# Macaron layer (FFN, linear attention, FFN): Sync queue order, LayerNorm of the fourth block, residual per block, whole W_r and W_v

## What was changed

The Sync queue sends the transposes of the next tile at the start of a position, and reloads three xr blocks behind them (in attention ahead of them), in place of one behind each store. The fourth block's statistics are taken after the last V product, and it is normalized at the start of the next position. The product of gate and V is added to the residual once per block of 1024 channels (two V groups). W_r and W_v of the first FFN come whole, TensorE takes R and V groups of tile 0 in plain order, and ScalarE mixes tile 1 only after tile 0's eight tanh. The half loads of the attention weights come one position later. In attention, ScalarE does half of the affine, the first block's output is finished ahead of it in a sequence's first tile, and ahead of the second FFN ScalarE starts mixing among its copies of QK.

```diff
-        for g in half_order(p):
-            if p == 0 and g < 2:
-                t.wait_ge(d_fv[g], 16)
+        for g in range(8):
             pe_xw(t, ("V", p, g), w["v"], g, kaT)
     def pe_attn(t, p):
         if a == 0:
             t.wait_ge(d_w["w_g"], 32)
             t.wait_ge(d_w["w_k"], 32)
-        t.wait_ge(v_xa, 8 * a + 8)
+        t.wait_ge(v_xa, 4 * a + 4)
+        t.wait_ge(act_xa, 4 * a + 4)
         for jc in range(8):
             pe_wx(t, ("G", p, jc), wa["g"], jc, xa)
...
             load_xp(sy, q)
         for p in range(NPOS):
             n, m = p + 1, p + 2
+            if is_attn(p):
+                for b in range(3):
+                    load_xr(sy, 4 * p + b)
             if n < NPOS and prepared_at(n) == p:
                 for b in range(4):
                     load_xp(sy, 4 * n + b)
             if n < NPOS:
                 for b in range(4):
                     transpose_block(sy, n, b)
+                if prepared_at(n) < p:
+                    load_xp(sy, 4 * n + 3)
+            if p and not is_attn(p):
+                for b in range(3):
+                    load_xr(sy, 4 * p + b)
             if m < NPOS and prepared_at(m) == p:
                 for b in range(3):
                     load_xp(sy, 4 * m + b)
                 if is_attn(p):
                     banks.evacuated(sy, ("AV", p, 2 * b + 1))
                 else:
-                    last = max(tuple(half_order(p)).index(2 * b + h) for h in range(2))
-                    sy.wait_ge(vy.sem, 8 * ffn_no(p) + last + 1)
+                    sy.wait_ge(vy.sem, 4 * ffn_no(p) + b + 1)
                 sy.dma_start(out=target(p)[rows(p, b), :], in_=xr[q % NXR][:]).then_inc(d_st[q % NXR], 16)
-                if q + NXR < 4 * NPOS:
-                    load_xr(sy, q + NXR)
-                if b == 1 and m < NPOS and prepared_at(m) == p:
-                    load_xp(sy, 4 * m + 3)
+                if b == 1:
+                    load_xr(sy, 4 * p + 3)
         for s in range(NXR):
             sy.wait_ge(d_st[s], 16 * len(range(s, 4 * NPOS, NXR)))
...
                         in_=W["w_fk"].rearrange("p (c d) -> p c d", c=8)[:, 2 * i:2 * i + 2, :]
                         ).then_inc(d_w0[i], 16)
         pool_rstd(g, 0, 1, 4)
-        for h in range(2):
-            load_w_columns(g, "w_fr", wf1["r"], h, d_fr[h])
-        for h in range(2):
-            load_w_columns(g, "w_fv", wf1["v"], h, d_fv[h])
+        load_w(g, "w_fr", wf1["r"], d_w["w_fr"])
+        load_w(g, "w_fv", wf1["v"], d_w["w_fv"])
         g.dma_start(out=brep[:], in_=BVR).then_inc(d_brep, 16)
-        for p in range(NPOS - 1):
-            pool_rstd(g, p + 1)
-            if p < 4:
-                load_w_half(g, ("w_g", "w_k", "w_q", "w_v")[p], 0)
-            elif p < 8:
-                load_w_half(g, ("w_g", "w_k", "w_q", "w_v")[p - 4], 1)
-            if p == 2 * NT - 1:
-                for name, last in (("w_fk", ("K", p, 7)), ("w_fr", ("K", p, 7)), ("w_fv", ("Q", p, 7))):
+        for n in range(1, NPOS):
+            pool_rstd(g, n)
+            for i in {2: (0,), 3: (1,), 4: (2,), 5: (3, 4), 6: (5,), 7: (6,), 8: (7,)}.get(n, ()):
+                load_w_half(g, ("w_g", "w_k", "w_q", "w_v")[i // 2], i % 2)
+            if n == 2 * NT:
+                for name, last in (("w_fk", ("K", n - 1, 7)), ("w_fr", ("K", n - 1, 7)),
+                                   ("w_fv", ("Q", n - 1, 7))):
                     banks.wait(g, last)
                     load_w(g, name, wf2[name[3:]], d_w2[name])
...
         s.activation(out=u32[:, m % 2, :], in_=xT[:, cc, X0 - 1:X0 - 1 + TT], func=AF.Identity,
                      scale=om[:, cc:cc + 1]).then_inc(act_u, 1)
+    def act_affine(s, n):
+        s.wait_ge(d_xT, 64 * n)
+        for cc in range(4, 8):
+            x = xT[:, cc, X0:X0 + TT]
+            s.activation(out=x, in_=x, func=AF.Identity, scale=gcol[:, cc:cc + 1],
+                         bias=bcol[:, cc:cc + 1]).then_inc(act_xa, 1)
+
     def act_ffn(s, p):
         f, n = ffn_no(p), p + 1
         mixes = n < NPOS and not is_attn(n)
             banks.evacuated(s, ("K", p, jc))
             s.activation(out=kaT[:, jc, :], in_=rl32[:, jc % 2, :], func=AF.Square,
                          scale=0.5).then_inc(act_ka, 1)
-        for i, g in enumerate(half_order(p)):
+        for g in range(8):
             if f % NT:
                 banks.evacuated(s, ("V", p - 1, g))
             ps = banks.wait(s, ("R", p, g))
             op = s.activation(out=th[:, g, :], in_=ps[:], func=AF.Tanh, scale=0.5)
             banks.release(op, ("R", p, g))
-            if mixes and 2 <= i < 6:
-                act_mix(s, n, 2 * (i - 2))
-                act_mix(s, n, 2 * (i - 2) + 1)
+            if mixes and prepared_at(n) < p and 2 <= g < 6:
+                act_mix(s, n, 2 * (g - 2))
+                act_mix(s, n, 2 * (g - 2) + 1)
         if mixes:
-            for i in range(8, 16):
+            for i in range(8 if prepared_at(n) < p else 0, 16):
                 act_mix(s, n, i)
+        elif n < NPOS:
+            act_affine(s, n)
     def act_attn(s, p):
         a, n = p - NT, p + 1
             ps = banks.wait(s, ("QK", p, j))
             op = s.copy(out=aT[:, j, :], in_=ps[:])
             banks.release(op, ("QK", p, j))
-        if not is_attn(n):
-            s.wait_ge(v_qt, 8 * a + 8)
-            for i in range(16):
+            if not is_attn(n) and 4 <= j < 8:
+                act_mix(s, n, 2 * (j - 4))
+                act_mix(s, n, 2 * (j - 4) + 1)
+        if is_attn(n):
+            act_affine(s, n)
+        else:
+            for i in range(8, 16):
                 act_mix(s, n, i)
...
     def v_affine(v, n):
         v.wait_ge(d_xT, 64 * n)
-        for cc in range(8):
+        for cc in range(4):
             x = xT[:, cc, X0:X0 + TT]
             v.tensor_scalar(out=x, in0=x, scalar1=gcol[:, cc:cc + 1], scalar2=bcol[:, cc:cc + 1],
                             op0=ALU.mult, op1=ALU.add).then_inc(v_xa, 1)
             for step in range(4):
                 v_prep(v, n, step)
         if later:
-            for b in range(3):
-                v_stats(v, m, b)
+            v_stats(v, m, 0)
+        if n < NPOS and prepared_at(n) < p:
+            v_normalize(v, n, 3)
+        if later:
+            v_stats(v, m, 1)
+            v_stats(v, m, 2)
         if mixes:
             banks.wait(v, ("K", p, 7))
             for i in range(8):
             for b in range(3):
                 v_normalize(v, m, b)
         if mixes:
-            banks.wait(v, ("R", p, half_order(p)[7]))
-        for i, g in enumerate(half_order(p)):
-            b, h = divmod(g, 2)
+            banks.wait(v, ("R", p, 7))
+        for b in range(4):
             q = 4 * p + b
-            banks.evacuated(v, ("R", p, g))
-            ps = banks.wait(v, ("V", p, g))
-            op = v.scalar_tensor_tensor(out=prod[:, i % 2, :], in0=th[:, g, :], scalar=1.0, in1=ps[:],
-                                        op0=ALU.add, op1=ALU.mult)
-            banks.release(op, ("V", p, g))
-            if mixes:
-                v_mixing(v, n, 8 + i)
-            banks.evacuated(v, ("V", p, g))
-            if h == 0:
-                v.wait_ge(d_xr[q % NXR], 16 * (q // NXR + 1))
-            y = xr[q % NXR][:, h * 512:(h + 1) * 512]
-            op = v.tensor_tensor(out=y, in0=prod[:, i % 2, :], in1=y, op=ALU.add)
+            for h in range(2):
+                g = 2 * b + h
+                banks.evacuated(v, ("R", p, g))
+                ps = banks.wait(v, ("V", p, g))
+                op = v.scalar_tensor_tensor(out=prod[:, h, :], in0=th[:, g, :], scalar=1.0, in1=ps[:],
+                                            op0=ALU.add, op1=ALU.mult)
+                banks.release(op, ("V", p, g))
+                if mixes:
+                    v_mixing(v, n, 8 + g)
+            banks.evacuated(v, ("V", p, 2 * b + 1))
+            v.wait_ge(d_xr[q % NXR], 16 * (q // NXR + 1))
+            op = v.tensor_tensor(out=xr[q % NXR][:], in0=prod.rearrange("p s t -> p (s t)"),
+                                 in1=xr[q % NXR][:], op=ALU.add)
             vy.done(v, op)
-            if i == 3 and later:
-                v_stats(v, m, 3)
-                v_normalize(v, m, 3)
+        if later:
+            v_stats(v, m, 3)
     def v_den(v, p):
...
             banks.release(op, ("QK", p, j))
         if ti == 0:
             v_den(v, p)
+            v_av(v, p, 0)
             v_affine(v, n)
         elif is_attn(n):
             v_affine(v, n)
             v_den(v, p)
+            v_av(v, p, 0)
         else:
             v_carry_in(v, n)
             v.wait_ge(v_qt, 8 * a + 8)
             for i in range(8):
                 v_mixing(v, n, i)
             v_den(v, p)
-        for g in range(8):
-            b, h = divmod(g, 2)
-            q = 4 * p + b
-            if h == 0:
-                v.wait_ge(d_xr[q % NXR], 16 * (q // NXR + 1))
-            ps = banks.wait(v, ("AV", p, g))
```

(42 more changed lines are left out.)

## The computation

```python
def ln(x): return (x - mean(x)) / sqrt(var(x) + 1e-5)         # over 1024 channels

def ffn(x):                                                   # x: [16, 2048, 1024] f32
    x_prev = x shifted by one token (zeros ahead of the first)
    xr = mu_r * x + (1 - mu_r) * x_prev
    xk = mu_k * x + (1 - mu_k) * x_prev
    return sigmoid(xr @ W_r) * (square(relu(xk @ W_k)) @ W_v)

def attn(x):
    xn = layer_norm(x, ln_g, ln_b)
    q, k, v = split(xn @ qkv_w + qkv_b, 3)
    k = k * sigmoid(xn @ gate_w + gate_b)
    q, k = elu(q) + 1, elu(k) + 1
    a = (q @ k.T) * lower_triangle                            # [2048, 2048] per sequence
    return (a @ v) / (sum(q * cumsum(k, tokens), channels) + 1e-6)

x = x + 0.5 * ffn(ln(x))
x = x + attn(ln(x))
x = x + 0.5 * ffn(ln(x))                                      # the same FFN weights
```

## Baseline

| | |
|---|---|
| time, median of 3 runs | 1531.87 us (1530.37 to 1535.31) |
| the profiled execution's own time | 1524.4 us |
| its span, slowest core (all: 1501.0 to 1522.8) | 1522.8 us |
| granted clock, mean of the slowest core | 0.970 |
| PE busy | 1383.7 us (91%) |
| DVE busy | 860.1 us (56%) |
| ACT busy | 567.6 us (37%) |
| POOL busy | 113.1 us (7%) |
| mean DMA rate | 129 GB/s |
| software DMA queue (weights), share of 16 engines' span | 9.2% |
| PE idle until w_fr arrived (two waits) | 9.1 us |
| PE idle ahead of the first V groups resumed, at 100.46 us | 27.61 us, ended by ACT |

### Profiler output for the unedited kernel

One profiled execution on the slowest core, in us unless ns is written; L12 is line 12 of the kernel. 1 busy time (PEld: TensorE's weight loads), 2 busy tenths in 40 slices (PEclk: granted clock), 3 DMA queues, 4 the chain that ended last, 5 costly groups with the idle time before them and its releaser, 6 DMA issues.

```text
span 1522.8 us, 20800 instructions; the slowest of 8 cores (1501.0 to 1522.8 us)
## 1 busy us (share of the span) xinstructions
PE 1383.7 (91%) x6479; PEld 626.5 (41%) x6608; DVE 860.1 (56%) x1502; ACT 567.6 (37%) x948; POOL 113.1 (7%) x217
## 2 busy tenths in 40 slices
PE   4638889888989999999999999999998899999998
PEld 2213334333434444444444444444443344444443
DVE  5334755575537765654714766563705766677653
ACT  3223535363542241321312232221415355455462
POOL 2101000110000100010100101010100100000000
PEclk9869899999999999999999999999999999999999
DMA  8986556755673333233222333333294555664443
GB/s 156 179 89 175 158 152 153 205 155 157 163 190 111 93 102 105 90 84 111 62 53 80 83 111 84 111 83 111 54 181 137 158 163 141 192 190 157 125 120 130
DMA packets 145195, 196.23 MB, mean 129 GB/s; under 512 B 102464, under 2 KB 106560, under 8 KB 143680
## 3 DMA queue, kind: packets, MB, share of 16 engines
q1 hardware_dynamic: 138624, 173.66, 40.3%
q0 software_dynamic: 6464, 21.23, 9.2%
HBM read 141.65 MB, written 50.33 MB: 126 GB/s over the span
## 4 chain that ended last, share of the span: by engine, by line
PE 47%; DMA 17%; issue 11%; DVE 10%; SPq 9%; ACT 5%; POOL 1%; DVEq 1%; ACTq 0%; POOLq 0%
PE ps L222 23%; PE ps L230 12%; SPq L347 8%; DMA y1s<-xr 6%; PE ps L302 6%; PE ps L286 6%; DVE xr L635 4%; DMA xT<-xn 3%; ACT RC L459 3%; DMA y<-xr 2%; DVE RB L626 2%; ACT RC L476 2%; DMA xp<-x 2%; DVE bst L541 1%; DMA y2s<-xr 1%
## 5 line engine op out<-in xcount | busy, mean ns | idle before, releaser
L222 PE MATMUL ps<-xT,RA 128*128 128x512 bf16 x1505 | 331.7, 379 | 1.6
L459 ACT ACTIVATE RC<-xT,cder 128x512 f32<-128x512 bf16 x256 | 176.2, 718 | 382.8 <-DMA xT<-xn 197.3
L588 DVE SCALAR_TENSOR_TENSOR RC<-xT,cols_s,RC 128x512 bf16<-128x512 bf16 x256 | 185.7, 747 | 231.4 <-ACT RC L459 231.2
L222 PEld LDWEIGHTS ps<-xT,RA 128*128 128x128 bf16 x1536 | 150.5, 98 | 181.9 <-issue 1.3
L230 PE MATMUL ps<-RB 128*128 128x512 bf16 x502 | 118.5, 394 | 44.9 <-ACT RC L476 44.3
L495 ACT ACTIVATE RC<-ps,cder 128x512 f32<-128x512 f32 x64 | 44.0, 687 | 280.7 <-PE ps L222 280.7
L541 DVE BATCH_NORM_STATS2 bst<-xp 128x6 f32<-128x512 f32 x186 | 118.8, 681 | 50.6 <-DMA xp<-x 35.9
L222 PE MATMUL ps<-RC,RB 128*128 128x512 bf16 x440 | 111.1, 407 | 27.9 <-DVE RB L626 27.4
L302 PE MATMUL ps<-RB,RC 128*128 128x512 bf16 x528 | 122.3, 388 | 11.6 <-DVE xr L712 10.6
L222 PE MATMUL ps<-RC,RA 128*128 128x512 bf16 x501 | 118.6, 390 | 14.7 <-DVE RB L626 14.0
L395 POOL TENSOR_SCALAR vare<-mv 128x1 f32<-128x1 f32 x96 | 28.3, 295 | 1309.9 <-DVE mv L543 1309.8
(11 more groups left out here) (61 smaller groups left out, 1185.6 us busy)
## 6 DMA issues: line engine op xcount, KB each, us to landing
xr<-x SPq DMA_DIRECT2D x32, 512.0 KB, 4.3
y1s<-xr SPq DMA_DIRECT2D x32, 512.0 KB, 5.1
xp<-y1s SPq DMA_DIRECT2D x32, 512.0 KB, 3.5
xr<-y1s SPq DMA_DIRECT2D x32, 512.0 KB, 4.1
y2s<-xr SPq DMA_DIRECT2D x32, 512.0 KB, 5.0
xp<-y2s SPq DMA_DIRECT2D x32, 512.0 KB, 5.1
xr<-y2s SPq DMA_DIRECT2D x32, 512.0 KB, 3.9
y<-xr SPq DMA_DIRECT2D x32, 512.0 KB, 4.0
```

Of the source, the lines that this page charges most:

```text
L222: op = t.matmul(out=ps[:], lhsT=w[:, cc, jc * 128:(jc + 1) * 128], rhs=act[:, cc, :], start=(cc == 0), stop=(cc == 7))
L459: s.activation(out=u32[:, m % 2, :], in_=xT[:, cc, X0 - 1:X0 - 1 + TT], func=AF.Identity, scale=om[:, cc:cc + 1]).then_inc(act_u, 1)
L588: v.scalar_tensor_tensor(out=dst[:, cc, :], in0=xT[:, cc, X0:X0 + TT], scalar=mu[:, cc:cc + 1], in1=u32[:, m % 2, :], op0=ALU.mult, op1=AL ...
```

## A guess before measuring

TensorE bounds the kernel, but it waits. First FFN -45, start -8, second FFN -8, attention -4 and +12 sum to -53 us, from 1531.87 to about 1479 us, range 1452 to 1508.

## Measured

New time over old: 0.9471, so faster.

The changed kernel takes 1451.65 us (median, 1450.6 to 1451.85) beside 1532.32 us (1530.37 to 1535.31) for the kernel before: ratio 0.9471, 95% interval 0.9454 to 0.9487, faster by 80.7 us.

The account below looks back on a forecast made before the run.

Parts of the forecast that it names:

- the two waits: First FFN: TensorE waits for transposes behind stores and for VectorE's mid-V LayerNorm; removing both takes 50.4 us a tile to 44.
- 3.71 us per tile: First FFN: K groups of TensorE wait 3.71 us for a bank while VectorE does the fourth block's LayerNorm mid-V.
- 39 us of VectorE work a tile: First FFN: VectorE has about 39 us of work a tile, so a tile can't fall much below 42 us.
- First FFN, forecast -45 us: First FFN, seven tiles: both waits go, a tile takes 44 us in place of 50.4, -45 us.
- Second FFN, forecast -8 us: Second FFN: of about 14 us of TensorE's waits for VectorE, the change gains 8 us.
- Start, forecast -8 us: Tile 0: V no longer waits 27.6 us for ScalarE; whole W_r and a wait at K remain, -8 us.
- Attention, forecast +8 us: Attention: -4 us in the two first tiles, +12 at the last position, where ScalarE waits for the transposed tile.

## Review

### Why the forecast had the direction and not the size

The main cause of the measured 80.7 us is the order of the Sync queue. Put alone on the kernel before, it took the time from 1525 to 1529 us down to 1457 to 1460 us; taken out of the changed kernel, it took 1451.65 us up to 1511.65 us. Before, each store was followed by a reload of the same buffer, which had to wait until the store had landed (9.5 us for one store of the first FFN), and the next tile's transposes stood behind the last reload. ScalarE waited for them in the middle of its tanh (197.3 us of waits for transposes over the kernel, 76.9 with the new order alone), and VectorE, mixing late, came late to the V products, so that TensorE waited for both.

All the rest of the change was worth 3 us together: against the order alone the start got 22.8 us shorter and the second FFN 0.7, the first FFN 14.0 us longer and the attention 6.7.

- The forecast said that TensorE bounds the FFNs and that the two waits, for the transposes behind the stores and for VectorE's LayerNorm in the middle of V, would both go. Only the second did: VectorE's part of TensorE's waits fell from 41.5 to 19.4 us, 15.6 of them at the start. Those for ScalarE's tanh fell from 44.3 to 14.2 us, but by tile 0's wait of 27.6; in tiles 1 to 7 they are 14.2 us where they were 16.7. With the order alone they were gone there, and with the LayerNorm put back in the middle of the changed kernel too, so the order removed them and the late LayerNorm brought them back. And the two waits aren't two causes. With the order alone, and LayerNorm still in the middle, the 35 waits for VectorE were 3, with 11.3 us: VectorE had only been late. So the forecast's reading of 3.71 us per tile as a price of the LayerNorm was wrong. Its 39 us of VectorE work a tile stand in no row either: VectorE was busy 29.0 to 30.3 us of each 50 us there. TensorE's own 41.5 us a tile are the bound that the runs show.

- First FFN, forecast -45 us (44 us a tile). This step failed: it fell by 34.4 us, 45.3 us a tile. The deferred LayerNorm, booked as a gain, was a loss. With it alone put back in the middle the kernel took 1432.07 us, some 20 us less than the changed one (14 by the ratios to the kernel before), and the first FFN 296.0 us, 42.3 a tile. The forecast had seen that a block would be loaded behind the transposes, but gave it no price: VectorE stood 13.03 us in front of that block's statistics, with the mixing behind them in its program, and the transposes took 11.4 us to issue with a weight load in flight, which the late LayerNorm itself had moved there.

- Second FFN, forecast -8 us. This step failed as well: -21.6. It counted only TensorE's 14 us of waits, and only part of them. On the slowest core the stage took 353.3 us before and 24 stretches of 13.82 us are 331.7, so 21.6 us were lost, 7.6 more than the waits. Of these 5.0 are slower matmuls behind the three waits over 2 us. After a wait of 3.70 us 32 matmuls took 8.78 us where others took 7.07; the granted clock was 0.66 over the four microseconds behind that wait and 0.91 over the next four, between the levels of 1.2 and 2.4 GHz, and 1.00 ahead of it. The changed kernel takes exactly 331.7 us there on every core. The Trainium skill, page "TensorE: Matmul & The Clock Gate", section "HAM oscillation — how this bites in real kernels", describes a kernel whose matmuls start cold again after each wait for data, at a cost beside the wait itself; the trace agrees, 1.7 us on top of 3.7. The VectorE loop had enough room once the tile came early: with the residual added by half, as before, this stage took 0.4 us more.

- Start, forecast -8 us, measured -21.4. The term was mis-sized: the forecast booked the V groups' wait for ScalarE, 27.6 us, against a new wait at K, and left out that tile 1's transposes might come earlier. Their issue took 34.73 us before and 6.93 after, and ended 18.8 us earlier in the mean of the cores. Putting back the column halves of W_r and W_v alone, or the early attention weights alone, left the time where it was (1450.85 and 1450.67 us), with 18.89 and 12.35 us of issue that ended nearly as early. Whether both together or ScalarE's new order in tile 0 makes the gain stays open.

- Attention, forecast +8 us (+12 for ScalarE's wait for the transposed tile among its QK copies, -4 elsewhere), measured +7.3. This step held: TensorE stood 15.58 us behind that copy at the last position, where it had waited 3.80 us in the kernel before, and the two waits of 3.4 and 3.5 us in the first tiles of the sequences became waits of 1.2 and 1.3 for ScalarE's affine. Those transposes took 31.68 us to issue, with the second FFN's weights loading, and 32.76 before. With the order alone the attention took 697.9 us, as before (697.3), so the 7 us come from the edits in attention.

The stages of the profiles add up to -70 us; of the rest of the 80.7 us, 8 are that the profiled execution of before, 1524.4 us, lay below the median of 1532.32, and 3 lie between the mean of the cores and the slowest one.

The failed steps gave 13.6 us (second FFN) and 13.4 us (start) too little gain and 10.6 us too much (first FFN); with the 11 us that the stages don't hold this makes the 27 us between 1479 and 1451.65. That the forecast isn't 38 us off is luck: in the first FFN it booked a loss as a gain, and this made up for 10.6 us of what it missed elsewhere. Adding the residual once per block is worth 10 us in the changed kernel, nearly all in the first FFN (with it by half the kernel took 1462.0 us), and had been given no term of its own.

### What to carry to other kernels

On a queue that issues in order, a reload that waits for a store to land also holds back all that stands behind it: send first what the next tile needs, and let the reloads follow. Before a wait is booked to the work that stands in front of it, look at how late that engine started; here removing the lateness removed 32 of 35 such waits, and moving the work itself cost 14 to 20 us, because its buffer came free later and the next load went behind the transposes. And a wait of TensorE is to be priced with the slower matmuls behind it, as the stage's length less its matmuls at full clock.

### What the runs showed of the hardware

In the changed kernel the issue of a tile's four DMA transposes took 5.3 to 7.1 us in the second FFN, where no weights are loaded, 11.4 to 12.6 us in most tiles of the first, with a half load of weights in flight, 17.2 us with two, and 31.7 us with the loads of three weights (last attention position). At the start it took 16.4 to 19.5 us with W_r and W_v in column halves, and 34.7 and 40.3 us with a half load of a third weight beside those. W_r whole, 4 MB of f32 read, had arrived at 43.98 us; with W_r and W_v in column halves both halves of W_r had arrived at 55.70 us, and nothing else of the program's loads was changed.
